# Loads of an eight-core attention kernel: activations in rows of 2 to 4 KB, and a broadcast load at another place in the queue

## The chip, the cores and the metric

The kernel runs on all 8 cores of one Trainium2 chip. Each core takes 8 of the 64 sequences and its own copy of the weights; the cores do not talk to each other. The time is device microseconds of the slowest core. The span of a core is the time from its first to its last instruction in one profiled execution.

## The reference

For each sequence (128 rows; x is 256 wide, `ctx_512` and `fside` are 128 wide, all float32):

```
out_a  = cross_attention(LN(x), LN(ctx))     # weights a: Wq, Wk, Wv, Wo with biases, LN gains and biases
out_v  = cross_attention(LN(x), LN(fside))   # weights v
o      = out_a + out_v + x
x1     = LN(o) @ fc_W + fc_b + o
result = x1 + softmax((x1 Wq + bq)(ctx Wk + bk)^T / 16) (ctx Wv + bv) Wo + bo
```

The kernel folds the weights first. `A = Wq Wk'^T` (per attention a and v), `W = Wv' Wo`, `M` and `W1` for the last layer, and `F` for the fc layer are computed on the chip from the loaded weights. Products of float32 are made of three matmuls in a fast format: a high part and a low part of each factor, without low times low.

## The kernel before

Each core treats its 8 sequences as four groups g = 0 to 3 of two (`PER = 2`). `X[g]` holds x of a group as 128 partitions x 2 sequences x 256; `YV[g]` holds ctx and fside beside each other, 128 x 2 x (2 x 128); `Y1T` holds ctx of all 8 sequences transposed, 128 x 8 x 128. There is no loop that repeats a schedule: each engine has a list of named steps written out by hand, which it runs in this order, and it waits on semaphores at the head of each step. An engine that waits holds up every step behind in its list.

**Loads.** Eighteen loads are issued without any wait by SP (lines 228 to 245) and four by ScalarE (lines 499 to 502: `YV[0]`, `Wk[0]`, `X[1]`, `X[2]`). SP's order: `col`, `X[0]`, `YV[1]`, `WqT[0]`, `YV[2]`, `Wk[1]`, `WqT[1]`, `key_w1`, `value_w[0]`, then `b1_row` (line 237), `X[3]` (238), `value_w[1]` (239), `YV[3]` (240), then `turned`, `Y1T` (242), `fcW`, `row`, `value_w1`. All share the core's 16 DMA engines. `b1_row` and `row` are broadcasts: a few rows of HBM (2 KB and 5 KB) are read once for each of the 128 partitions. `b1_row` holds the biases of the first LayerNorm of both attentions; the trace calls it `b_row`.

**The steps around these loads.** VectorE (lines 1115 to 1227) runs, after the statistics of groups 0 to 2: `norm_fside(1)`, `query_offset(0)` (waits for `b1_loaded`; the dot product of line 899 with `b1_row`), `high_A(1)`, `query_offset(1)`, `low_A(1)` (which completes `A_ready`), `low_x(1)`, `measure_x(3)`, `measure_yv(3)`, `aggregate_in(3)`, `norm_fside(2)`, `largest(0)`, and some steps later `average_F`, which waits for `row` and `turned`. TensorE runs `multiply_W(0)`, `values(1)` (waits for `value_w[1]`; line 591), `queries(0)` and `queries(1)` (wait for both halves of A; 24 matmuls, lines 584 to 586), `turn_x(2)`, `turn_yv(2)` (waits for `norm_fside(2)`), `scores(0)`. GpSimd starts `scale_in(3)` when VectorE has done `aggregate_in(3)`, and adds the rows of `row` in `sum_rows` (line 283).

Of the kernel before, what the change touches and what calls it, by code (L numbers as in the profile page):

```python
# [27 lines left out]
CORES = 8  # L28
BATCH, SEQ, DQ, DK, E = 64 // CORES, 128, 256, 128, 256
EPS = 1e-5  # L30
SCALE = float(E) ** -0.5
PER = 2
NG = BATCH // PER
# [35 lines left out]
def build(nc, x, yv, y1T, cols, rows, b1_rows, wk, wqT, values_w, layer1_keys_w, layer1_values_w, fc_w, turned_w, out):  # L69
    with ExitStack() as stack:  # L70
        def sb(name, shape, dt=F32):
            return stack.enter_context(nc.sbuf_tensor(name, shape, dt))

        def sem(name):
            return stack.enter_context(nc.semaphore(name))

        def each(name, shape, dt=F32):
            return [sb(f"{name}{g}", shape, dt) for g in range(NG)]
# [7 lines left out]
        value_w = [sb(f"value_w{a}", [128, E + CE * DQ]) for a in range(2)]  # L86
# [41 lines left out]
        X, YV = each("X", [128, PER, DQ]), each("YV", [128, PER, 2, DK])  # L128
        Y1T = sb("Y1T", [128, BATCH, SEQ])
# [24 lines left out]
        value_w_loaded = [sem(f"value_w_loaded{a}") for a in range(3)]  # L154
        x_loaded = [sem(f"x_loaded{g}") for g in range(NG)]
        yv_loaded = [sem(f"yv_loaded{g}") for g in range(NG)]
        y1T_loaded = sem("y1T_loaded")
# [48 lines left out]
        def sequences(t, g):  # L206

            return t[PER * g:PER * g + PER].rearrange("b q d -> q b d")
# [17 lines left out]
        @block.sync  # L226
        def _(sp):
            sp.dma_start(col[:], cols).then_inc(cols_loaded, 16)
            sp.dma_start(X[0][:], sequences(x, 0)).then_inc(x_loaded[0], 16)
            sp.dma_start(YV[1][:].rearrange("p b a d -> p b (a d)"), sequences(yv, 1)).then_inc(yv_loaded[1], 16)  # L230
            sp.dma_start(WqT[0][:].rearrange("p e d -> p (e d)"), wqT[0]).then_inc(WqT_loaded[0], 16)
            sp.dma_start(YV[2][:].rearrange("p b a d -> p b (a d)"), sequences(yv, 2)).then_inc(yv_loaded[2], 16)
            sp.dma_start(Wk[1][:], wk[1]).then_inc(Wk_loaded[1], 16)
            sp.dma_start(WqT[1][:].rearrange("p e d -> p (e d)"), wqT[1]).then_inc(WqT_loaded[1], 16)
            sp.dma_start(key_w1[:], layer1_keys_w).then_inc(layer1_key_w_loaded, 16)
            sp.dma_start(value_w[0][:], values_w[0]).then_inc(value_w_loaded[0], 16)
            sp.dma_start(b1_row[:].rearrange("p r d -> p (r d)"), b1_rows.partition_broadcast(128)).then_inc(b1_loaded, 16)
            sp.dma_start(X[3][:], sequences(x, 3)).then_inc(x_loaded[3], 16)
            sp.dma_start(value_w[1][:], values_w[1]).then_inc(value_w_loaded[1], 16)
            sp.dma_start(YV[3][:].rearrange("p b a d -> p b (a d)"), sequences(yv, 3)).then_inc(yv_loaded[3], 16)  # L240
            sp.dma_start(turned[:].rearrange("p c d -> p (c d)"), turned_w).then_inc(turned_loaded, 16)
            sp.dma_start(Y1T[:], y1T.rearrange("b d k -> d b k")).then_inc(y1T_loaded, 16)
            sp.dma_start(fcW[:].rearrange("p c d -> p (c d)"), fc_w).then_inc(fc_loaded, 16)
            sp.dma_start(row[:].rearrange("p r d -> p (r d)"), rows.partition_broadcast(128)).then_inc(rows_loaded, 16)
            sp.dma_start(value_w1[:], layer1_values_w).then_inc(value_w_loaded[2], 16)
            for g in range(NG - 1):

                sp.wait_ge(final_added, PER * g + PER)
                sp.dma_start(sequences(out, g), X1[g][:]).then_inc(stored, 16)
            for b in range(PER):  # L250

                sp.wait_ge(final_added, PER * (NG - 1) + b + 1)
                sp.dma_start(out[PER * (NG - 1) + b], X1[NG - 1][:, b, :]).then_inc(stored, 16)

            sp.wait_ge(stored, 16 * (NG - 1 + PER))
# [108 lines left out]
        def _(act):  # L364
# [3 lines left out]
            def warm_exp():  # L368

                act.wait_ge(consts_made, 1)  # L370
                act.activation(warm[:], zeros[:, 0:2], ACT.Exp)
# [124 lines left out]
                act.wait_ge(ctx1T_ready, g + 1)  # L496
                copy(chi[g][:, 0:256], bank[C1T_BANK[g]][:, 0:256], c1hi_made)

            act.dma_start(YV[0][:].rearrange("p b a d -> p b (a d)"), sequences(yv, 0)).then_inc(yv_loaded[0], 16)
            act.dma_start(Wk[0][:], wk[0]).then_inc(Wk_loaded[0], 16)  # L500
            act.dma_start(X[1][:], sequences(x, 1)).then_inc(x_loaded[1], 16)
            act.dma_start(X[2][:], sequences(x, 2)).then_inc(x_loaded[2], 16)
            warm_exp()
            copy_keys(0)
            copy_A(0)
# [783 lines left out]
```

## Time and profile before

| | |
|---|---|
| time, median of 2 runs | 82.11 us (81.33 and 82.90) |
| profiled execution, its own time | 81.97 us |
| span of its slowest core (core 0) | 79.8 us |
| spans of the 8 cores | 77.1 to 79.8 us |
| TensorE busy / VectorE busy | 64.0 us (80%) / 58.9 us (74%) |
| ScalarE busy / GpSimd busy | 43.4 us (54%) / 38.2 us (48%) |
| DMA packets, bytes | 6199, 7.83 MB |
| HBM read / written | 6.70 MB / 1.05 MB |

The busy shares are averages over a phase in which the loads come in (up to about 25 us), where VectorE and TensorE have gaps, and a phase in which both are busy nearly all the time.

### The profile page before, as it was taken

The numbers are of one execution on the slowest core, as the hardware profiler recorded it, in microseconds if no ns is written. First come the engines' busy times: TensorE is split into PE (matmuls) and PEld (weight loads), VectorE is DVE, ScalarE is ACT, GpSimd is POOL, SyncE is SP. The second block draws the span as 40 slices with busy tenths as digits, with TensorE's granted clock in tenths as the row PEclk, the third lists the DMA queues.
The fourth block names the chain that finished last, engine by engine and source line by source line (L and its number), as shares of the span: only waits on it lengthen the run. The fifth ranks groups of instructions, "written<-read, shape, count | busy, mean of one in ns | idle before, by whom it ended". The sixth has DMA issues, their size and how long they took to land.

```text
span 79.8 us, 1485 instructions; the slowest of 8 cores (77.1 to 79.8 us)
## 1 busy us (share of the span) xinstructions
PE 64.0 (80%) x458; PEld 59.4 (74%) x458; DVE 58.9 (74%) x188; ACT 43.4 (54%) x137; POOL 38.2 (48%) x62
## 2 busy tenths in 40 slices
PE   5930967999319999997739898969999999999830
PEld 5920843999129999996639796959999998879720
DVE  0051956861879008999998999999999988987970
ACT  0610305359910499988708996520176799987300
POOL 6000289878001850878910574788989563200000
PEclk9999999999975899999999999999999999999999
DMA  0796999898999951000000000000000000000365
GB/s 0 218 117 188 342 256 299 219 133 165 263 282 281 319 207 71 11 4 0 0 0 0 0 8 0 4 0 0 0 0 0 8 0 4 0 0 0 131 213 181
DMA packets 6199, 7.83 MB, mean 98 GB/s; under 512 B 560, under 2 KB 4912, under 8 KB 6192
## 3 DMA queue, kind: packets, MB, share of 16 engines
q1 hardware_dynamic: 5232, 6.83, 31.0%
q10 hardware_dynamic: 960, 0.92, 4.3%
q8 instruction: 3, 0.05, 0.2%
q14 instruction: 4, 0.03, 0.1%
HBM read 6.70 MB, written 1.05 MB: 97 GB/s over the span
## 4 chain that ended last, share of the span: by engine, by line
DVE 32%; PE 21%; DMA 20%; ACT 10%; SPq 8%; issue 4%; DVEq 1%; ACTq 0%
DMA value_w<-in_values_w 20%; DVE scratch L899 10%; PE bank L584 5%; PE bank L585 4%; PE bank L586 4%; ACT prob L452 4%; DVE X L1111 3%; DVE nmax L1039 2%; DVE Flo L895 2%; ACT residual L472 2%; DVE lo L895 2%; DVE clo L895 2%; DVE outst L1059 2%; ACT prob L488 2%; DVE nmax L1096 2%
## 5 line engine op out<-in xcount | busy, mean ns | idle before, releaser
L366 ACT ACTIVATE hi<-bank 128x512 fp32r<-128x512 f32 x12 | 7.1, 597 | 7.6 <-PE bank L683 6.6
L895 DVE TENSOR_TENSOR lo<-bank,hi 128x512 fp32r<-128x512 f32 x12 | 8.0, 682 | 0.8 <-ACT hi L366 0.8
L584 PE MATMUL bank<-Whi,chi 128*128 128x256 f32 x24 | 7.4, 307 | 0.3 <-DVE clo L895 0.3
L298 POOL TENSOR_TENSOR prob<-prob,ri 128x512 f32<-128x512 f32 x4 | 4.5, 1123 | 5.9 <-DVE ri L1044 5.9
L288 POOL TENSOR_TENSOR wide_var<-mv,epsilon 128x6 f32<-128x6 f32 x4 | 0.8, 203 | 13.1 <-DVE mv L1021 13.1
L452 ACT ACTIVATE prob<-bank,nmax 128x128 f32<-128x128 f32 x16 | 5.7, 380 | 2.5 <-DVE nmax L1039 2.5
L586 PE MATMUL bank<-Whi,clo 128*128 128x256 f32 x24 | 6.7, 280 | 0.0
L585 PE MATMUL bank<-Wlo,chi 128*128 128x256 f32 x24 | 6.7, 279 | 0.0
L330 POOL TENSOR_TENSOR residual<-X,key_bias_row 128x512 f32<-128x512 f32 x4 | 5.1, 1281 | 3.1 <-DVE X L1074 3.1
L324 POOL TENSOR_TENSOR residual<-O,biases 128x512 f32<-128x512 f32 x4 | 5.3, 1330 | 1.8 <-DVE O L1053 1.8
L445 ACT ACTIVATE tT<-bank,cc 128x256 f32<-128x256 f32 x8 | 3.3, 471 | 4.9 <-PE bank L586 4.8
L1039 DVE TENSOR_REDUCE nmax<-bank 128x4 f32<-128x512 f32 x4 | 2.7, 677 | 4.2 <-PE bank L716 4.2
L729 PE MATMUL bank<-probT,yvn 128*128 128x128 f32 x32 | 4.3, 278 | 1.7 <-DVE Wlo L895 1.7
L598 PE MATMUL bank<-zeros 128*128 128x128 f32 x20 | 4.8, 429 | 1.0 <-POOL zeros L265 1.0
L318 POOL TENSOR_TENSOR residual<-X,attn_bias 128x512 f32<-128x512 f32 x4 | 5.4, 1370 | 0.1
L290 POOL TENSOR_TENSOR rstd<-wide_var,nhalf 128x6 f32<-128x6 f32 x4 | 5.3, 1329 | 0.3
L1006 DVE BATCH_NORM_STATS2 st<-X 128x6 f32<-128x256 f32 x8 | 3.0, 414 | 3.3 <-DMA X<-in_x 3.3
L584 PE MATMUL bank<-Fhi,hi 128*128 128x256 f32 x16 | 4.7, 295 | 0.8 <-DVE lo L895 0.8
L729 PEld LDWEIGHTS bank<-probT,yvn 128*128 128x128 f32 x32 | 3.9, 192 | 1.9 <-DVE Wlo L895 1.9
L598 PEld LDWEIGHTS bank<-zeros 128*128 128x128 f32 x20 | 4.5, 331 | 1.0 <-POOL zeros L265 1.0
L584 PE MATMUL bank<-hi,Ahi 128*128 128x256 f32 x16 | 5.1, 322 | 0.0
L585 PE MATMUL bank<-lo,Ahi 128*128 128x256 f32 x16 | 4.9, 306 | 0.0
(137 smaller groups left out, 229.6 us busy)
## 6 DMA issues: line engine op xcount, KB each, us to landing
YV<-in_yv SPq DMA_DIRECT2D x3, 256.0 KB, 9.8
value_w<-in_values_w SPq DMA_DIRECT2D x2, 384.0 KB, 13.6
out<-X SPq DMA_DIRECT2D x3, 256.0 KB, 2.3
row<-in_rows SPq DMA_DIRECT2D x1, 640.0 KB, 13.4
WqT<-in_wqT SPq DMA_DIRECT2D x2, 257.0 KB, 9.6
X<-in_x SPq DMA_DIRECT2D x2, 256.0 KB, 10.7
X<-in_x ACTq DMA_DIRECT2D x2, 256.0 KB, 8.8
turned<-in_turned_w SPq DMA_DIRECT2D x1, 512.0 KB, 17.0
```

What stands on the lines that cost most here:

```text
L290: pool.tensor_tensor(rstd[g][:], wide_var[g][:], nhalf[:], ALU.pow).then_inc(in_step, 1)
L318: pool.tensor_tensor(residual[g][:], X[g][:], twice(attn_bias[:]), ALU.add).then_inc(x_biased, 1)
L324: pool.tensor_tensor(residual[g][:], O[g][:], twice(biases[:, 1, :]), ALU.add).then_inc(o_biased, 1)
L366: act.activation(dst, src, ACT.Copy, scale=scale).then_inc(s, 1)
L452: last = act.activation(prob[g][:, j, :], bank[T_BANK[g]][:, 128 * j:128 * j + 128], ACT.Exp, bias=nmax[g][:, j:j + 1], scale=1.0, accum_o ...
L584: pe.matmul(dst, hi, rhi, start=first, stop=False)
L585: pe.matmul(dst, hi, rlo, start=False, stop=False)
L586: return pe.matmul(dst, lo, rhi, start=False, stop=last)
L598: pe.matmul(bank[WARM_BANK][:, 0:128], zeros[:], zeros[:], start=True, stop=True)
L729: last = pe.matmul(bank[CT_BANK[g]][:, part(a, b)], yvn[g][:, b, a, :], probT[g][:, part(a, b)], start=True, stop=True)
L895: dve.tensor_tensor(dst, src, high.bitcast(F32), ALU.subtract).then_inc(s, 1)
L899: return dve.tensor_tensor_reduce(scratch[:, k, :], mat, row, scale, begin, ALU.mult, ALU.add, dst)
```

## The change

The host lays out x, the pair ctx/fside and the transposed ctx so that each partition's part of a load is one contiguous stretch: 2 KB for `X[g]` and `YV[g]` (before two of 1 KB each), 4 KB for `Y1T` (before eight of 512 B). The tiles in the core's memory and all that computes on them stay as they are. On SP's queue the load of `b1_row` goes from ahead of `X[3]` to behind `YV[3]`.

```
             sp.dma_start(col[:], cols).then_inc(cols_loaded, 16)
-            sp.dma_start(X[0][:], sequences(x, 0)).then_inc(x_loaded[0], 16)
-            sp.dma_start(YV[1][:].rearrange("p b a d -> p b (a d)"), sequences(yv, 1)).then_inc(yv_loaded[1], 16)
+            sp.dma_start(X[0][:].rearrange("p b d -> p (b d)"), x[0]).then_inc(x_loaded[0], 16)
+            sp.dma_start(YV[1][:].rearrange("p b a d -> p (b a d)"), yv[1]).then_inc(yv_loaded[1], 16)
...
             sp.dma_start(value_w[0][:], values_w[0]).then_inc(value_w_loaded[0], 16)
+            sp.dma_start(X[3][:].rearrange("p b d -> p (b d)"), x[3]).then_inc(x_loaded[3], 16)
+            sp.dma_start(value_w[1][:], values_w[1]).then_inc(value_w_loaded[1], 16)
+            sp.dma_start(YV[3][:].rearrange("p b a d -> p (b a d)"), yv[3]).then_inc(yv_loaded[3], 16)
             sp.dma_start(b1_row[:].rearrange("p r d -> p (r d)"), b1_rows.partition_broadcast(128)).then_inc(b1_loaded, 16)
-            sp.dma_start(X[3][:], sequences(x, 3)).then_inc(x_loaded[3], 16)
-            sp.dma_start(value_w[1][:], values_w[1]).then_inc(value_w_loaded[1], 16)
-            sp.dma_start(YV[3][:].rearrange("p b a d -> p b (a d)"), sequences(yv, 3)).then_inc(yv_loaded[3], 16)
             sp.dma_start(turned[:].rearrange("p c d -> p (c d)"), turned_w).then_inc(turned_loaded, 16)
-            sp.dma_start(Y1T[:], y1T.rearrange("b d k -> d b k")).then_inc(y1T_loaded, 16)
+            sp.dma_start(Y1T[:].rearrange("p b k -> p (b k)"), y1T).then_inc(y1T_loaded, 16)
...
+    def beside_sequences(t):
+        return t.reshape(CORES, NG, PER, SEQ, -1).transpose(0, 1, 3, 2, 4).reshape(CORES, NG, SEQ, -1)
     split = {
-        "x": get("x"),
-        "yv": np.stack([get("ctx_512"), get("fside_BxSxS_0")], axis=2).reshape(CORES * BATCH, SEQ, 2 * DK),
-        "y1T": get("ctx_512").transpose(0, 2, 1),
+        "x": beside_sequences(get("x")),
+        "yv": beside_sequences(np.stack([get("ctx_512"), get("fside_BxSxS_0")], axis=2)),
+        "y1T": get("ctx_512").reshape(CORES, BATCH, SEQ, DK).transpose(0, 3, 1, 2).reshape(CORES, DK, BATCH * SEQ),
     }
```

The other loads of `X` and `YV` change in the same way.

## Rows read from the trace of the kernel before

**Rows 1.** Spans of cores 0 and 2, with the mean granted TensorE clock.
```profile
core 0: 79.8 us, clock 0.979
core 2: 78.1 us, clock 0.999
```
**Rows 2.** The chain of waits, core 0: start us, us, what.
```profile
7.42 16.00 DMA value_w<-in_values_w
...
24.75 0.21 PE bank L584
...
26.58 0.12 PE bank L584
...
33.62 0.85 DVE scratch L899
```
**Rows 3.** SP's queue in order of time, core 0: start us, us issuing, load.
```profile
5.88 0.74 SPq L237 DMA_DIRECT2D b_row<-in_b_rows  x1
...
8.02 0.45 SPq L240 DMA_DIRECT2D YV<-in_yv  x1
```
**Rows 4.** DMA issues of the page: size, us from issue to landing.
```profile
b_row<-in_b_rows SPq DMA_DIRECT2D x1, 256.0 KB, 14.3
```
**Rows 5.** The tile YV, core 0; the longest is the load of YV[3].
```profile
DMA to landing us min/median/max: 3.8/8.6/16.0
```
**Rows 6.** VectorE in order of time, core 0: start us, us, what, [idle before].
```profile
20.33 0.49 DVE L899 CUSTOM_DVE_ANT_0 scratch<-AT,b_row 128x256 f32<-128x256 f32 x1 [1.98 <-DMA b_row<-in_b_rows]
...
21.66 0.60 DVE L917 SCALAR_TENSOR_TENSOR Alo<-bank,col,Ahi 128x128 fp32r<-128x128 f32 x2
...
25.45 0.57 DVE L1029 TENSOR_SCALAR yvn<-YV,rstd,shift 128x128 f32<-128x128 f32 x2
30.18 0.69 DVE L1039 TENSOR_REDUCE nmax<-bank 128x4 f32<-128x512 f32 x1 [4.16 <-PE bank L716]
```
**Rows 7.** TensorE in order of time, core 0: `multiply_W(0)`, then `values(1)`.
```profile
19.61 1.03 PE L591 MATMUL bank<-value_w,VT 128*128 128x256 f32 x4
23.56 1.19 PE L591 MATMUL bank<-C,value_w 128*128 128x128 f32 x4 [2.92 <-DMA value_w<-in_values_w]
```
**Rows 8.** Stretches, core 0: the last three are granted clock, DMA share, GB/s.
```profile
4.00:8.00 4.00, 0.76 (x4) 0.47 (x3) 1.39 (x6) 0.22 (x2) 0.00 (x0) 1.00 0.82 153
8.00:12.00 4.00, 3.22 (x11) 2.77 (x12) 3.07 (x21) 0.62 (x2) 2.23 (x5) 1.00 1.01 301
16.00:20.00 4.00, 4.00 (x32) 3.86 (x31) 1.70 (x10) 3.02 (x8) 3.23 (x7) 1.00 0.91 150
23.00:27.00 4.00, 3.44 (x18) 3.47 (x19) 2.39 (x14) 0.00 (x0) 1.30 (x2) 0.58 1.00 295
```
**Rows 9.** GpSimd in order of time, core 0: its wait for `row`.
```profile
32.19 0.73 POOL L283 TENSOR_TENSOR attn_bias<-row 128x256 f32<-128x256 f32 x1 [3.10 <-DMA row<-in_rows]
```
**Rows 10.** DMA packets by size, and by queue, of the page, core 0.
```profile
DMA packets 6199, 7.83 MB, mean 98 GB/s; under 512 B 560, under 2 KB 4912, under 8 KB 6192
...
q1 hardware_dynamic: 5232, 6.83, 31.0%
q10 hardware_dynamic: 960, 0.92, 4.3%
```
**Rows 11.** SP's queue, VectorE and TensorE in order of time, core 2.
```profile
8.80 0.66 SPq L240 DMA_DIRECT2D YV<-in_yv  x1
...
19.32 0.49 DVE L899 CUSTOM_DVE_ANT_0 scratch<-AT,b_row 128x256 f32<-128x256 f32 x1 [1.25 <-DMA b_row<-in_b_rows]
...
21.16 0.68 PE L591 MATMUL bank<-C,value_w 128*128 128x128 f32 x4 [0.56 <-DMA value_w<-in_values_w]
...
25.68 0.63 PE L697 MATMUL bank<-ident,yvn 128*128 128x128 f32 x4 [0.53 <-DVE yvn L1029]
...
30.83 0.46 DVE L899 CUSTOM_DVE_ANT_0 scratch<-turned,row 128x256 f32<-128x256 f32 x1
```
**Rows 12.** The tile YV, core 2; the longest is the load of YV[3].
```profile
DMA to landing us min/median/max: 3.6/8.1/14.7
```

More of the change, by code:

```diff
@@ L228, in _ @@
             sp.dma_start(col[:], cols).then_inc(cols_loaded, 16)
-            sp.dma_start(X[0][:], sequences(x, 0)).then_inc(x_loaded[0], 16)
-            sp.dma_start(YV[1][:].rearrange("p b a d -> p b (a d)"), sequences(yv, 1)).then_inc(yv_loaded[1], 16)
+            sp.dma_start(X[0][:].rearrange("p b d -> p (b d)"), x[0]).then_inc(x_loaded[0], 16)
+            sp.dma_start(YV[1][:].rearrange("p b a d -> p (b a d)"), yv[1]).then_inc(yv_loaded[1], 16)
             sp.dma_start(WqT[0][:].rearrange("p e d -> p (e d)"), wqT[0]).then_inc(WqT_loaded[0], 16)
-            sp.dma_start(YV[2][:].rearrange("p b a d -> p b (a d)"), sequences(yv, 2)).then_inc(yv_loaded[2], 16)
+            sp.dma_start(YV[2][:].rearrange("p b a d -> p (b a d)"), yv[2]).then_inc(yv_loaded[2], 16)
             sp.dma_start(Wk[1][:], wk[1]).then_inc(Wk_loaded[1], 16)
@@ L497, in high_ctx1 @@
                 copy(chi[g][:, 0:256], bank[C1T_BANK[g]][:, 0:256], c1hi_made)
-            act.dma_start(YV[0][:].rearrange("p b a d -> p b (a d)"), sequences(yv, 0)).then_inc(yv_loaded[0], 16)
+            act.dma_start(YV[0][:].rearrange("p b a d -> p (b a d)"), yv[0]).then_inc(yv_loaded[0], 16)
             act.dma_start(Wk[0][:], wk[0]).then_inc(Wk_loaded[0], 16)
-            act.dma_start(X[1][:], sequences(x, 1)).then_inc(x_loaded[1], 16)
-            act.dma_start(X[2][:], sequences(x, 2)).then_inc(x_loaded[2], 16)
+            act.dma_start(X[1][:].rearrange("p b d -> p (b d)"), x[1]).then_inc(x_loaded[1], 16)
+            act.dma_start(X[2][:].rearrange("p b d -> p (b d)"), x[2]).then_inc(x_loaded[2], 16)
             warm_exp()
@@ L1279 @@
     for name, a in split.items():
-        aps[name] = nc.dram_tensor(f"in_{name}", (BATCH, *a.shape[1:]), mybir.dt.from_np(a.dtype), kind="ExternalInput").ap()
+        aps[name] = nc.dram_tensor(f"in_{name}", a.shape[1:], mybir.dt.from_np(a.dtype), kind="ExternalInput").ap()
     out = nc.dram_tensor("out_0", (BATCH, SEQ, DQ), F32, kind="ExternalOutput").ap()
@@ L1284 @@
     in_maps = [{**{f"in_{name}": layout(a) for name, a in shared.items()},
-                **{f"in_{name}": layout(a[BATCH * core:BATCH * core + BATCH]) for name, a in split.items()}}
+                **{f"in_{name}": layout(a[core]) for name, a in split.items()}}
                for core in range(CORES)]
```

## The prediction

> **What bounds the kernel now.** I read first the spans of the cores: core 0 ends last, at 79.8 us; core 2, on which the loads came in otherwise, at 78.1 [rows 1]. Its profiled execution took 81.97 us, 2.17 us more than its span of 79.8; the two timed runs have their median at 82.11, so a sum made on the profiled execution is also one on the median within 0.2%, while the two runs themselves lie 1.9% apart. Then the chain of waits of core 0: up to 23.42 us it is nothing but issues on SP's queue and the landing of `value_w[1]`; from there TensorE (`values(1)`, then the 24 matmuls of `queries(0)` and `queries(1)` from 24.75), VectorE's first `largest` at 30.18, and `average_F` at 33.62 [rows 2, 6]. Behind that VectorE is nearly always the next link. So only what happens in the first 25 us is at stake, and it counts by when `queries(0)` can start and when `average_F` can.
>
> `queries(0)` needs two things. `value_w[1]` must be in, since `values(1)` stands ahead of it on TensorE [rows 2, 7]. And both halves of A must be split, which hangs on the broadcast: `query_offset(0)` waits for it on VectorE, and `high_A(1)`, `query_offset(1)`, `low_A(1)` are queued behind. The broadcast was issued at 5.88 and took 14.3 us, so it landed at 20.2 [rows 3, 4]; VectorE went on at 20.33 after 1.98 us of idling and finished `low_A(1)` at 22.26 [rows 6]. A was thus ready 1.3 us before TensorE came to ask. The broadcast had a second effect: between 16 and 20 us the core's DMA engines were busy 0.91 of the time but moved 150 GB/s, against 301 between 8 and 12 [rows 8]. The three loads behind it landed late for that reason, the last, `YV[3]`, at 8.02 + 16.0 = 24.0 [rows 3, 5].
>
> **The move of the broadcast.** It goes on SP's queue from ahead of `X[3]`, `value_w[1]` and `YV[3]` to behind them; nothing else changes place. Those three are 896 KB; at the 300 GB/s of the undisturbed stretches [rows 8] they take 3.06 us.
> What this takes away: `value_w[1]` lands some 4 us sooner, about 19.5, and `values(1)` runs straight behind `multiply_W(0)`, which ends at 20.64 [rows 7]. The 2.92 us wait of TensorE for it is gone.
> What it adds: the broadcast lands at T instead of 20.2, and VectorE waits that much longer with eight pieces of work queued behind (`high_A(1)` to `norm_fside(2)`, until now done at 26.0 [rows 6]). T has these ends. At the latest the four loads share the time they have now, and the broadcast takes the last place: 24.0, less 0.4 us for the rows joined (below), is 23.6. At the earliest the broadcast in its new place slows nothing: then the 2.0 us lost between 16 and 20 us (half of 4 us at half the rate) come back as well, 21.6. I take 20.2 + 3.06 - 0.3 = 23.0 (0.3 is the part of the 0.4 that falls to the six loads ahead of it now), because the broadcast's slowness is in the reading of one 2 KB stretch 128 times, which it keeps.
> From T the wait list is as now: `low_A(1)` ended 2.05 us after the landing, so `queries(0)` starts at T + 2.15 = 25.15, against 24.75. **+0.4 us**, by a wait for `b1_loaded` in place of the one for `value_w[1]`.
> The clock: TensorE had idled from 20.64 to 23.56 and the granted clock over 23 to 27 us was 0.58, a mix of its two levels, 1.2 and 2.4 GHz: 0.84 of these 4 us, to about 26.4, were at the lower one [rows 7, 8]. There a matmul of the chain took 0.21 us instead of 0.12 [rows 2]. `values(1)` stood in that part (1.19 us). Now it is done before, TensorE idles from 21.3 to 25.15, and if the clock comes back as long after the restart as it does now (2.8 us) 13 of the 24 matmuls are slow, not 8. **+0.4 us.**
> What else is queued behind VectorE: `norm_fside(2)` is done at about T + 5.1 = 28.1, and `turn_yv(2)` asks for it after the queries (4.1 us) and `turn_x(2)` (0.44), at T + 6.7: covered by 1.6 us, and if TensorE ran at full clock still by 0.4. Between the end of `norm_fside(2)` and `largest(0)` VectorE has idled 4.16 us until now, which takes in the work moved there [rows 6]. `average_F` also needs `row`, which landed at 32.1 [rows 9]; it starts at 33.62, so `row` is covered by 1.5 us now, by 2.3 after. An earlier `row` is worth nothing on this core.
>
> **The joined rows.** X and YV go from 256 rows of 1 KB a load to 128 of 2 KB, eight loads; Y1T from 1024 of 512 B to 128 of 4 KB. That is 1024 packets fewer ahead of T and 896 fewer after. From the two load queues, as a cost per packet and one per byte: q1's 31.0% of 16 engines is 396 us for 5232 packets and 6.83 MB, q10's 4.3% is 55 us for 960 and 0.92 MB [rows 10]; that solves to 53 us a MB and 6 ns a packet. 1024 packets over 16 engines are **0.4 us** (it is in T), Y1T's 0.35 us, hidden with its landing long before its use. Nothing to 2 us are the ends, the second from the rival below. Joining works: 6192 - 4912 = 1280 packets are of 2 KB and more, just ten loads of 128 rows that are 2 to 5 KB today [rows 10], so a contiguous row of that size goes as one packet, and the rival that the layout changes nothing on the wire falls nearly away (in T, 0.4 us).
> The Trainium skill, Perfetto Trace Analysis, section DMA Optimizations, says that DMAs under 2 KB carry significant per-transfer overhead and that batching 2 KB up can improve throughput dramatically. By that the loads up to 24 us would be several microseconds shorter and the sum would come out faster. The rows of this trace speak against it: 301 GB/s from 8 to 12 us, where mostly 1 KB rows moved, and 295 from 23 to 27, where mostly long ones did [rows 8].
>
> **The other cores.** Core 2 tells what the wait for the broadcast costs where `value_w[1]` was early. It ran `values(1)` from 21.16 to 21.84, had the broadcast at about 19.2, `YV[3]` at 8.80 + 14.7 = 23.5, and began `average_F` at 30.83 [rows 11, 12]. There T = 19.2 + 2.8 = 22.0, the queries start at 24.15 instead of 21.84, +2.3, of which 0.5 was spent waiting for `yvn` further on anyway [rows 11]: 78.1 + 1.8 = 79.9 of span. Core 0 comes to 79.8 + 0.8 = 80.6. Not all of a delay at `average_F` reaches the end: core 0 began it 2.8 us after core 2 and ended 1.7 after it [rows 1, 2, 11]. So between 0.5 and 0.8 us: I take 0.7, **82.7 us**, slower by 0.9% than the profiled execution.
>
> **Rivals.**
> - **Hidden.** The broadcast is cheaper in its new place, T is at 22.6 or below, and one wait ends where the other did. For it: the broadcast held up others, so its cost was partly theirs. Even at T = 21.6 on core 0, core 2 (T = 23.5 - 2.4 = 21.1, queries at 23.25) still loses 0.9, 79.0 of span: 81.2 us, and up to 82.1 with T at 22.6. Chance 0.18.
> - **Short rows were the brake.** From 4 to 8 us the engines were busy 0.82 of the time and moved 153 GB/s [rows 8], when hardly anything but 1 KB rows was in the queues. If rows of 2 KB do this at 300, everything lands 2 us sooner: core 0 starts its queries at 23.15 (-1.6), core 2 at 22.2 (+0.4), spans 78.2 and 78.5, hence 80.6 us, or 80.2 where core 0's clock stays up too and the delay is passed on by 0.6. Against: the same 1 KB rows at 301 a moment later. Chance 0.19.
> - **The wait of VectorE decides everywhere, and takes the clock along** (slower). T at its late end, 23.6 on core 0 and 23.1 on core 2, and core 2's TensorE, idle 3.9 us where it was 0.6, falls to the low level as core 0's did after 2.9. Queries there at 25.25 (+3.4, less 0.5) and some 16 matmuls at 0.21 (+1.5): 78.1 + 4.4 = 82.5, hence 84.7 us; at 0.6 of the delay 83.0. It decides once a core like this is over 3.5 us late, a span of 81.6. For it: all eight cores have the same order on VectorE. Against: the trace's spread of loads over engines. Chance 0.23.
> - The likeliest, above, has 0.40, with 82.0 to 83.6 as its own range (T from 22.5 to 23.6).
>
> **Numbers.** 2% is about what a measurement of this kernel can tell from no change. Faster by more than that takes the second rival's better half and a little more: 0.16. Slower by more, over 83.75: most of the third and the tail of the likeliest: 0.26. Within: 0.58. The range that leaves 0.2 out is 80.8 to 84.4.
>
> **What would show it.** In the changed kernel VectorE's wait ahead of the first dot with `b_row` should be 4 to 5 us on core 0, TensorE's wait should stand ahead of the queries and name VectorE's `Alo`, `values(1)` should run near 20.7, the packets should be 1920 fewer, and the rate from 16 to 20 us should be near 300 GB/s with the dip behind 19 us. I am wrong if the landing of `YV[3]` falls below 18 us (short rows were the brake), or if the broadcast lands before 21.6 on core 0.

## The result

The changed kernel takes 83.62 us as the median of its timed runs (83.28 to 85.82); the kernel before took 81.77 in the same session. The ratio is 1.0245, with a 95% interval of 1.0199 to 1.0292: slower by some 2.0 us, where 0.9% was forecast. The profiled execution took 82.57 us, less than any timed run, so the profile shows the loss at its smallest. (Ratios compare only executions in which neither half of the chip ran slower at a lower clock, medians are over all, and the profiles of three kernels below, move only, X and YV joined only and joined ahead only, are of executions that the ratios leave out.)

The page of the changed kernel, its span, granted clock in 40 slices, and DMA totals, against [rows 1, 10]:

```profile
span 80.3 us, 1485 instructions; the slowest of 8 cores (77.6 to 80.3 us)
...
PEclk9999999999995699999999999999999999999999
...
DMA packets 4279, 7.83 MB, mean 97 GB/s; under 512 B 560, under 2 KB 1840, under 8 KB 4272
```

The packets are 1920 fewer, as the joined rows should make them. The chain of waits of core 0 (start us, us, what), against [rows 2]:

```profile
7.74 14.58 DMA b_row<-in_b_rows
22.46 0.48 DVE scratch L899
...
24.45 0.58 PE bank L584
...
30.80 0.69 DVE nmax L1039
...
35.27 0.62 DVE scratch L899
```

Where `value_w[1]` stood, the broadcast stands: it lands at 22.3 us. Behind it come the dot with it, the two halves of A, and only then the queries. TensorE of core 2 in order of time (start us, us, what, idle before), against [rows 11]:

```profile
19.89 0.61 PE L591 MATMUL bank<-C,value_w 128*128 128x128 f32 x4
24.22 0.38 PE L584 MATMUL bank<-hi,Ahi 128*128 128x256 f32 x1 [3.72 <-DVE Alo L917]
...
27.00 0.41 PE L584 MATMUL bank<-hi,Ahi 128*128 128x256 f32 x1
```

`values(1)` runs early, at 19.89 instead of 21.16, and helps nobody: the queries wait 3.7 us for `Alo`, start at 24.22 instead of 21.59 (the 21.84 of the prediction is the end of `values(1)`), and from 25.8 us on run into the low clock (0.41 us a matmul instead of 0.28). Core 0, by contrast, starts its queries at 24.45, as before at 24.40. So on the slowest core of the profile before, which I had reasoned on, the start of the queries moved least; the others were brought up to it. Its span grew by 0.5 us (79.8 to 80.3), that of core 1 by 2.5 and those of cores 2 and 4 by 1.8; core 3, which ran its queries at the low clock before and not after, got 0.4 shorter. The stretches of core 0 (the last three figures are granted clock, DMA share, GB/s), against [rows 8]:

```profile
16.00:20.00 4.00, 4.00 (x28) 3.87 (x27) 2.31 (x12) 2.35 (x8) 2.36 (x5) 1.00 0.99 249
20.00:24.00 4.00, 2.04 (x15) 1.74 (x13) 1.54 (x7) 3.16 (x9) 0.66 (x2) 1.00 0.90 222
24.00:28.00 4.00, 3.55 (x18) 3.55 (x19) 3.43 (x17) 0.52 (x2) 0.79 (x2) 0.57 0.90 266
```

On core 0 the dip has moved with the broadcast and is shallower: 249 and 222 GB/s where it was 150. But 150 was the lowest of the eight cores: as means over them the rate went from 214 and 281 GB/s in the first two of these stretches to 237 and 246.

### The profile page after: what moved, and what is told of

Its sections match the earlier page's. It is cut to its first block, busy times and chain, and to the rows that moved or that the text cites. A ratio compares the mean times of both kernels' runs of the same rounds, so it can differ in the third digit from the quotient of the medians.

```text
span 80.3 us, 1485 instructions; the slowest of 8 cores (77.6 to 80.3 us)
## 1 busy us (share of the span) xinstructions
PE 64.7 (81%) x458; PEld 60.0 (75%) x458; DVE 58.9 (73%) x188; ACT 43.5 (54%) x137; POOL 38.1 (47%) x62
## 2 busy tenths in 40 slices
DMA packets 4279, 7.83 MB, mean 97 GB/s; under 512 B 560, under 2 KB 1840, under 8 KB 4272
## 4 chain that ended last, share of the span: by engine, by line
DVE 34%; PE 21%; DMA 18%; ACT 10%; SPq 8%; issue 4%; DVEq 1%; ACTq 0%
DMA b_row<-in_b_rows 18%; DVE scratch L899 10%; PE bank L584 5%; PE bank L585 5%; PE bank L586 5%; ACT prob L452 4%; DVE X L1111 3%; DVE lo L895 3%; DVE nmax L1039 2%; DVE Flo L895 2%; ACT residual L472 2%; DVE yvn L1029 2%; DVE clo L895 2%; DVE outst L1059 2%; ACT prob L488 2%
## 5 line engine op out<-in xcount | busy, mean ns | idle before, releaser
L584 PEld LDWEIGHTS bank<-hi,Ahi 128*128 128x128 f32 x16 | 3.7, 232 | 3.0 <-DVE Alo L917 2.6
```

The costliest lines, as they stand in the source:

```text
L584: pe.matmul(dst, hi, rhi, start=first, stop=False)
```

## The experiments

All run on eight cores, each timed beside the kernel before in its session. The table has the ratio and its interval, and from each kernel's profile the mean over the eight cores of when the last DMA engine had done a load, and of when the queries start (the latest core in brackets), in us.

```
kernel                     ratio   interval         broadcast value_w[1] YV[3]  row    queries
before                     1                          19.1     22.1     23.0   31.2   22.7 (24.4)
changed                    1.0245  1.0199..1.0292     22.0     17.9     18.8   29.4   24.1 (24.6)
layout only                0.9728  0.9646..0.9811     17.1     20.2     21.2   28.6   21.4 (22.4)
move only                  1.0105  0.9966..1.0244     22.3     18.4     19.6   31.0   24.4 (26.1)
changed, dots late         0.9815  0.969..0.994       22.1     18.2     19.0   29.4   21.0 (21.6)
changed, 24 fillers        1.0148  1.007..1.0227      22.5     18.2     19.0   29.5   26.3 (26.9)
changed, 12 fillers        1.006   1.0017..1.0104     21.8     18.0     19.0   29.5   24.1 (25.2)
Y1T joined only            0.9959  0.9907..1.0011     19.9     22.1     23.3   29.7   22.8 (23.7)
X, YV joined only          0.9793  0.9699..0.9888     17.3     20.8     21.7   30.3   21.4 (22.5)
changed, copies in HBM     0.9662  0.9595..0.9729     20.0     18.1     19.2   26.2   22.1 (22.9)
layout, copies, old place  0.9605  0.9542..0.9669     17.0     18.9     19.8   26.6   20.8 (21.5)
copies only                0.9726  0.9651..0.98       17.5     19.9     20.6   28.5   21.2 (22.6)
joined ahead only          0.9902  0.9845..0.9958     17.3     20.8     22.1   31.0   21.5 (22.8)
joined behind only         0.9951  0.9899..1.0002     19.3     21.6     23.0   30.9   22.2 (23.1)
```

**One half of the change each.** Layout only puts the broadcast back:

```
+            sp.dma_start(b1_row...).then_inc(b1_loaded, 16)
             sp.dma_start(X[3][:].rearrange("p b d -> p (b d)"), x[3]).then_inc(x_loaded[3], 16)
             ...
             sp.dma_start(YV[3]...)
-            sp.dma_start(b1_row...).then_inc(b1_loaded, 16)
```

> The changed kernel with the broadcast back in its old place ahead of X[3]; only the joined rows are left. Theory W (the later landing of the broadcast, which holds up VectorE's list and through it TensorE, is the whole loss): the broadcast lands at 19 to 20 us, the queries start near value_w[1]'s landing of about 22, and with row landing about 2.5 us earlier than before the time is 80.6 to 81.8 us, ratio 0.985 to 1.00 to the kernel before. Rival L (the joined rows themselves cost the time): 83 us or more.

It measured 0.9728, better than either theory said. The loss is the move's alone, and the layout is a gain that the move hid: between the two kernels lies a factor of 1.0245 / 0.9728 = 1.053, some 4.2 us, which the move costs once the rows are joined. TensorE of core 2 in this kernel, in order of time:

```profile
21.57 0.68 PE L591 MATMUL bank<-C,value_w 128*128 128x128 f32 x4 [0.67 <-DMA value_w<-in_values_w]
22.01 0.37 PE L584 MATMUL bank<-hi,Ahi 128*128 128x256 f32 x1
```

Here `value_w[1]` is again what ends last, by 0.67 us, and A is there when it is asked for.

Move only is the reverse edit on the kernel before.

> The kernel before with only the broadcast moved behind YV[3]; rows of 1 KB and 512 B stay. Theory W: the broadcast lands at 22.5 to 23.6 us, VectorE idles over 3 us ahead of the dot with it, 83.4 to 84.2 us, ratio 1.02 to 1.03. Rival L: 81.8 us, ratio 1.00.

VectorE of core 2 in this kernel waits as the wait theory says:

```profile
21.93 0.48 DVE L899 CUSTOM_DVE_ANT_0 scratch<-AT,b_row 128x256 f32<-128x256 f32 x1 [4.06 <-DMA b_row<-in_b_rows]
```

All eight cores of this profile were at the low clock in a part of the queries. The time is inconclusive: the ratio rests on two executions, 82.61 and 83.33 us, and its interval reaches from 0.997 to 1.024. The wait is where the theory has it; its price is not shown by this kernel.

**Taking the queue out from behind the wait.** The loads are those of the changed kernel; only VectorE's list differs:

```
             norm_fside(1)
-            query_offset(0)
             high_A(1)
-            query_offset(1)
             low_A(1)
             low_x(1)
             measure_x(3)
             measure_yv(3)
             aggregate_in(3)
             norm_fside(2)
+            query_offset(0)
+            query_offset(1)
             largest(0)
```

> The changed kernel, loads as they are, with both query_offset steps of VectorE taken from ahead of high_A(1) and low_A(1) and put behind norm_fside(2). Theory W: nothing that TensorE needs is behind the wait any more; the queries start near 21.5 us on all cores, low_A(1) ends near 20.5, the tensor clock stays up, and the time is 80.0 to 81.3 us, ratio 0.98 to 0.995. Rival R (with the queries early, row or VectorE's own list ends last, so that the gain stops there): 81.5 to 82. If neither the wait nor the clock is the cause: 83.5, as the changed kernel.

VectorE of core 2 in this kernel:

```profile
20.35 0.61 DVE L917 SCALAR_TENSOR_TENSOR Alo<-bank,col,Ahi 128x128 fp32r<-128x128 f32 x2
...
24.35 0.47 DVE L899 CUSTOM_DVE_ANT_0 scratch<-AT,b_row 128x256 f32<-128x256 f32 x1
```

The broadcast lands at 22.1 as in the changed kernel, nobody waits for it, `Alo` is done at 20.96, the queries start at 21.0 as a mean, and the ratio is 0.9815. The same late load is harmless once nothing urgent is queued behind its wait. This is the direct proof of the mechanism: 1.0245 to 0.9815 by the order of VectorE's list alone. It takes away the wait and the low clock behind it together (no core of this profile was at the low clock between 20 and 30 us); the next kernels part the two.

**The clock.** A row of matmuls of zeros between `values(1)` and `queries(0)`, into a bank that the queries overwrite:

```
             values(1)
+            for _ in range(24):
+                pe.matmul(bank[T_BANK[0]][:, 0:128], zeros[:], zeros[:], start=True, stop=True)
             queries(0)
```

> The changed kernel with 24 matmuls of zeros (128x128) on TensorE between values(1) and queries(0), some 2.6 us at full clock, into a bank that queries(0) overwrites. Theory W alone (the wait itself, not the clock): the queries start at the same 24 to 24.6 us and the time stays at 83.4 to 83.8. Theory C (about 1.4 us of the loss is the low clock that the idle stretch brings): the granted clock stays at 1.0 over 23 to 27 us on nearly all cores, the first matmuls of the queries take 0.12 us instead of 0.21, and the time is 82.0 to 82.8 us.

I had sized it wrong: the 24 took 5.3 us and put the queries off to 26.3 us as a mean, 2.1 later than in the changed kernel. The ratio was 1.0148 all the same, no worse than 1.0245. Half as many:

> The changed kernel with 12 matmuls of zeros between values(1) and queries(0); 24 of them took 5.3 us and themselves put the queries off by some 2 us. Now they take 2.65 us and end ahead of low_A(1), so the queries start at 24 to 24.6 us as in the changed kernel. Theory C (clock): granted clock 1.0 over 23 to 27 us, the queries 1.2 to 1.4 us shorter, time 82.0 to 82.7 us. Wait alone: 83.4 to 83.8.

TensorE of core 0 in the kernel with 12 fillers, in order of time (line 811 is the fillers; each 32-bit matmul leaves two records):

```profile
22.18 0.61 PE L591 MATMUL bank<-C,value_w 128*128 128x128 f32 x4
22.62 2.84 PE L811 MATMUL bank<-zeros 128*128 128x128 f32 x24
25.22 0.36 PE L584 MATMUL bank<-hi,Ahi 128*128 128x256 f32 x1
```

And its stretch, core 0:

```profile
24.00:28.00 4.00, 4.00 (x37) 4.00 (x36) 3.51 (x17) 0.99 (x4) 0.71 (x2) 1.00 0.90 200
```

The granted clock is 1.00, where it was 0.57 on the same core of the changed kernel, and all eight cores kept it. The queries start at the same mean of 24.1 us and `turn_x(2)` behind them comes at 27.0 instead of 28.1. The ratio falls from 1.0245 to 1.006. So of the 4.2 us that the move costs beside joined rows about 1.5, give or take 0.5, hang on the clock; the other 2.7 are as much as the mean start of the queries lost to the wait, from 21.4 to 24.1. The joined rows give back some 2.2, and 2.0 are left. On core 0, where `values(1)` ran late, the fillers even cost some 0.7 us of their own.

**Which rows.** Y1T alone, and X and YV alone:

> The kernel before with Y1T alone in rows of 4 KB; X, YV and the broadcast as before. With the joined rows and the broadcast in its old place the time was 0.973 of before. Theory Y (the 512 B rows of Y1T, behind which row is queued, were what the joining cured): row lands near 29 us instead of 31.2 as a mean over the cores, value_w[1] as before near 22, ratio 0.975 to 0.99. Theory X (the 1 KB rows of X and YV did it, through value_w[1]): row at 30.5 or later, ratio 0.99 to 1.00. By the 6 ns a packet of the prediction: row 0.35 us sooner, ratio 1.00.

> The kernel before with X and YV alone in rows of 2 KB; Y1T stays at 512 B and the broadcast at its old place. Theory Y: value_w[1] 0.5 us sooner, row 0.5 us sooner, ratio 0.99 to 1.00. Theory X: value_w[1] lands near 20.3 us, row near 29.5, ratio 0.975 to 0.985.

Y1T alone brought `row` in 1.5 us sooner and gave 0.9959, not clear of no change; X and YV alone gave 0.9793. So it is mostly the rows of 1 KB. The queries start at 21.4 instead of 22.7, and `row` comes 0.9 us sooner; the two were not parted. With the loads that stand ahead of the broadcast joined alone (groups 0 to 2), or those behind it alone (group 3):

> The kernel before with 2 KB rows for groups 0 to 2 of X and YV only, the six loads that stand ahead of the broadcast; X[3] and YV[3] behind it and Y1T as before. All eight joined gave 0.979. If the loads ahead of the broadcast matter (they bring the DMA engines to it less apart): b_row lands at 17.3 us, ratio 0.975 to 0.985. If those behind it do: b_row at 19, ratio 0.99 to 1.0.

> The kernel before with 2 KB rows for X[3] and YV[3] only, the loads behind the broadcast. If the loads behind the broadcast matter (short rows beside the broadcast): b_row lands at 17.3 us, ratio 0.975 to 0.985. If those ahead do: b_row at 19, ratio 0.99 to 1.0.

The broadcast comes 1.8 us sooner with the loads ahead joined (17.3 against 19.1 as a mean) and as before with those behind joined, although `value_w[0]`, the load just ahead of it, lands within 0.4 us of the same time (15.9 and 16.3): 1.4 us pass between the two loads in the one kernel, 3.0 in the other. The times, 0.9902 and 0.9951, come to 0.985 together; neither is as large alone as I gave it for the case that its side matters. With the loads ahead joined the queries start at 21.5 us, as early as with all eight, and still the ratio is 0.9902 against 0.9793; the intervals overlap, and what the later loads add is open.

**The broadcast itself.** The two bias rows are stored 128 times in HBM, so that each partition reads its own:

```
-            sp.dma_start(b1_row[:]..., b1_rows.partition_broadcast(128)).then_inc(b1_loaded, 16)
+            sp.dma_start(b1_row[:]..., b1_rows).then_inc(b1_loaded, 16)
...
-        "b1_rows": np.concatenate([...]),
+        "b1_rows": np.tile(np.concatenate([...]), (128, 1)),
```

> The changed kernel with the two bias rows stored 128 times in HBM, so that each partition reads its own 2 KB instead of all reading the same; the load stays behind YV[3]. Theory H (one stretch of HBM read by 16 DMA engines at once is the slowness): it lands about 1 us behind YV[3], at 19.8 to 20.3 instead of 22.2, the queries start near 22 us, the time is 80.5 to 81.5 us. Rival (a 256 KB load in that place costs what it costs): it lands at 22 and the time stays at 83.5.

> Joined rows, the bias rows stored 128 times in HBM, and their load at its old place ahead of X[3]. With the copies behind YV[3] the time was 0.966 of before and VectorE still waited 1.3 to 2.9 us for them. Theory W with H: the load lands at 17.3 us, VectorE does not wait, value_w[1] lands at 18.5 to 19, the queries start at 20.8 to 21.2 instead of 22.1, ratio 0.950 to 0.962. Rival (TensorE's own list ahead of the queries or a later link ends last): 0.966 as with the copies late.

> The kernel before with only the bias rows stored 128 times; rows of 1 KB and 512 B stay, the load keeps its place. Theory I (joining X and YV gained 2% because it made the broadcast itself land sooner, 1.3 us behind value_w[0] instead of 3.1): without a broadcast in that place there is little left for the joining to gain; this kernel has b_row at 17.5, value_w[1] at 19.5 and is at 0.96 to 0.975 by itself, within 1% of the joined one with copies early. Theory P (each 1 KB packet costs much more than 6 ns): 0.98 to 0.99, with value_w[1] over 20.5.

VectorE of core 0 with joined rows and the copies in the late place:

```profile
20.30 0.49 DVE L899 CUSTOM_DVE_ANT_0 scratch<-AT,b_row 128x256 f32<-128x256 f32 x1 [1.95 <-DMA b_row<-in_b_rows]
```

The stretch of core 0 with joined rows and the copies in the old place:

```profile
16.00:20.00 4.00, 4.00 (x28) 3.69 (x28) 2.74 (x10) 2.98 (x8) 2.82 (x6) 1.00 1.01 327
```

In the late place the same 256 KB land 0.8 us behind `YV[3]` instead of 3.2; in the old place the rate over 16 to 20 us is 327 GB/s, against 150 in [rows 8], and 337 against 214 as means over the cores. The packets are as many with the copies as with the broadcast (4279 with joined rows, 6199 without), so not their number makes the difference, but that all of them read the same 2 KB. With the copies in the old place the queries start right behind `values(1)` (20.50 and 20.86 us on core 0), with no wait named, and the kernel is at 0.9605 of before (78.80 us against 82.19), the best of all and 6% ahead of the changed one. Copies alone, on the kernel before, give 0.9726. Joining Y1T, X and YV on top of them is worth 1.2% (0.9605 / 0.9726), against 2.7% beside the broadcast; the two intervals barely overlap, and that the joining helps more beside a broadcast is likely and not settled.

## Why the prediction was wrong

The range held the time, the sign was right, and the wait stood where it was said; the size was not right, because two terms of the sum, of opposite sign, were both put too low. The profiled execution took 82.57 us, 0.1 from the 82.7 of the forecast, and cores 0 and 2 came to 80.3 and 79.9 of span where 80.6 and 79.9 were said. That is in part luck: all eleven timed executions were slower, and core 2 came out right although its clock term was missing, because less of its delay was passed on than was counted.

- **T, the landing of the broadcast: right on core 2, 0.7 too late on core 0.** I took 23.0 on core 0 and 22.0 on core 2; they had 22.3 and 22.1. So core 0 met the condition of the rival "hidden", T at 22.6 or below, for which 81.2 to 82.1 us were given, and the kernel took 83.62: what the other cores lost decided, whether or not the two waits hid each other on core 0.
- **The start of the queries: as T.** On core 2 24.15 was said and 24.22 measured, on core 0 25.15 and 24.45. Wait, releaser (`Alo`) and place were as described. That core 0 would wait 4 to 5 us was too much, it was 3.28, because the steps ahead of the wait had come later too. For the same reason `values(1)`, said to run near 20.7, ran at 21.43 there; and the rate from 16 to 20 us was 249 GB/s, not near 300.
- **The clock, "+0.4 us": the step that failed.** It was worked out as the difference on core 0, which in the kernel before already had its queries at the low level, and left to the slower rival for the others. On core 0 it was about right: from the start of the queries to `turn_x(2)` 4.38 us passed instead of 3.82. On core 2, where the sum had nothing, 4.06 passed instead of 2.97. Before, two of eight cores were at the low level in that stretch; in the changed kernel five were, in the one profile of only the move all eight, with layout only, dots late or 12 fillers none. The runs with 12 fillers price it at 1.8% of the kernel, some 1.5 us. The rival had the mechanism and, for core 2, +1.5 where 1.1 came; its time, 84.7, was too late, since T came no later than I had it.
- **Core 0 as the measure: part of the same error.** The slowest core of one profile is partly chance: the queries there started at 24.4 where the mean was 22.7. A change that makes every core late (24.1 as a mean, 23.0 the earliest) shows least on that core. Over the timed executions that the ratio compares the slowest core's span was 81.5 us as a mean (six executions), where the sum had 80.6; for the kernel before it was 79.6 over the later sessions (26 executions), close to the 79.8 of its profile. The mean core went from 78.6 to 79.7.
- **The joined rows, "0.4 us": too small as well.** Layout only gave 2.7%, 2.2 us. The 6 ns a packet, from two queues' totals, do not account for it. The time of the packets of both load queues, added up over the 16 engines and as a mean over the cores, was 441 us before and 437 with layout only (421 with copies only); before, single cores had 424 to 454. What short rows do to a broadcast behind them (1.8 us on its landing) is not in that cost, nor are the 4.5 us that Y1T's 512 B rows took from `turned`'s landing to their own, 2.1 when joined, as means. The rival for it, "short rows were the brake", had 80.6 us for the whole change (its lower end, 80.2, leaves out core 2, whose +0.4 passed on by 0.6 gives 80.5), and its reason, the stretch from 4 to 8 us, fell (core 0 moved 223 GB/s there instead of 153, but landings did not gain): `X[0]` lands at 6.2 us as a mean, before at 6.0, `value_w[0]` at 15.9, before at 16.0.
- **"An earlier `row` is worth nothing"**: right for this change, since `row` came 1.8 us sooner and `average_F` 2.3 us later, from 32.0 to 34.2 as a mean. It was read from core 0, and is not so for the kernel before as a whole: on cores 1, 5 and 7 `average_F` waited 0.7 to 1.2 us for `row`. VectorE of core 1, before:

```profile
31.00 0.43 DVE L899 CUSTOM_DVE_ANT_0 scratch<-turned,row 128x256 f32<-128x256 f32 x1 [1.18 <-DMA row<-in_rows]
```

- **The delay passed on in part: right in kind.** In the two profiled executions, as means over the cores, `turn_x(2)` is 2.1 us later, `average_F` 2.3, the addition behind the dots (line 982) 1.5, and the spans 1.0. One reason stands in the rows of VectorE and GpSimd of core 0, first before, then changed:

```profile
30.79 0.59 DVE L1029 TENSOR_SCALAR yvn<-YV,rstd,shift 128x128 f32<-128x128 f32 x2
...
31.40 1.60 DVE L1029 TENSOR_SCALAR yvn<-YV,rstd,shift 128x128 f32<-128x128 f32 x2
...
30.57 0.73 POOL L283 TENSOR_TENSOR attn_bias<-row 128x256 f32<-128x256 f32 x1
31.38 1.28 POOL L318 TENSOR_TENSOR residual<-X,attn_bias 128x512 f32<-128x512 f32 x1
```

With `row` in earlier, GpSimd's work on it falls beside `norm_fside(3)` on cores 0, 1, 2 and 4, and there its two instructions take 1.5 to 1.7 us in sum; on the other four, where it does not, 0.7 to 0.8. Before, GpSimd's work fell beside the dots of `average_F`, which now take 1.1 us instead of 1.6 as a mean. So on core 0 `average_F` starts 1.6 us later and the step behind it 0.5. That the one engine's work slows the other's is read from these rows; no experiment moved one of them.

The Trainium skill, Perfetto Trace Analysis, section DMA Optimizations, which I had weighed against the rates of two stretches, says that DMAs under 2 KB carry significant per-transfer overhead. Joining 1 KB rows to 2 KB alone measured 0.9793, so this case bears it out in direction, if not as an overhead in the packets' own time (441 against 437 us above); the equal rates that I held against it, 301 and 295 GB/s, were means over 16 engines and did not show when the last engine was done.

What stays open: why the broadcast lands sooner behind joined rows when `value_w[0]`, just ahead of it, does not, and how much of the joining's gain would be left in a kernel without any broadcast (`row` is one too, and was not changed).

## What to carry to other kernels

Before a load is moved back in a queue, look at who waits for it and what stands behind that waiting step on its engine: here two dots that were needed late stood ahead of the steps that TensorE was waiting for, and moving the dots, not the load, was worth 4%. Reckon such a change on the mean core as well as on the slowest, and allow for the clock that an idle TensorE can lose on every core that had kept it. A small constant for all partitions can be stored once for each of them instead of broadcast: here, where other loads were waited for at the same time, that alone was worth 2.7%.

## What the hardware showed that I had not expected

- A broadcast of 2 KB to 128 partitions took 3.2 us behind the load ahead of it, its 128 copies 0.8 us, both 256 KB in the same place; and with the copies the loads behind it came 2.2 to 2.4 us sooner (`value_w[1]` 22.1 to 19.9, `YV[3]` 23.0 to 20.6).
- A gap of 2.42 us on TensorE of core 0 was followed by a stretch, 24 to 28 us, at a granted clock of 0.57, that is 3.4 of the 4 us at the lower of its two levels; some 2.8 us of matmuls of zeros in the gap kept the higher one on all eight cores and bought 1.8% of the kernel. Not every such gap was followed by a fall: after 2.64 us on core 3 and 2.99 on core 5 of the same profile the granted clock was 1.00 from 24 to 28 us.
- Two VectorE instructions on 128x128 tiles took 1.60 us beside GpSimd's additions on core 0 of the changed kernel, and 0.59 ahead of them in the kernel before.
